# A fused cross-attention and feed-forward layer: the opening order with keys' and values' weights split apart

## The edit

The split of the keys' and values' weights becomes two steps, each with its own load semaphore. The keys' split moves ahead of the split of the embedding; the values' split comes behind the first position half. On ScalarE the normalisation goes ahead of the gates' tanh. The context tiles and the keys' weights are loaded before the first half of the positions. TensorE transposes the embedding and forms the keys before the first position tile, which goes to another bank.

```diff
-    ("ewT", 0): (0,), ...
+    ("ewT", 0): (4,), ...
...
             fetch_x(0, 0)
             fetch_x(0, 1)
+            fetch_ctx(0, 0)
+            fetch_wk()
+            fetch_ctx(0, 1)
             fetch_positions(0)
-            fetch_ctx(0, 0)
-            fetch_ctx(0, 1)
-            fetch_wkv()
+            fetch_wv()
             fetch_positions(1)
             fetch_wqo()
...
-            def wkv_upper():
-                act.wait_ge(load["wkv"], 32)
-                nc.scalar.activation(wkv_hi[:], raw_wkv, ACT.Copy).then_inc(hi_ok["wkv"], 1)
+            def wkv_upper(i):
+                act.wait_ge(load[("wk", "wv")[i]], 16)
+                c = slice(i * D, (i + 1) * D)
+                nc.scalar.activation(wkv_hi[:, :, c], raw_wkv[:, :, c], ACT.Copy).then_inc(hi_ok["wkv"], 1)
...
-            gates_and_bias()
             normalise(0, 0, 0)
             normalise(0, 0, 1)
-            exp_positions(0)
-            ewT_upper(0)
+            wkv_upper(0)
             emb_upper(0, 0)
             emb_upper(0, 1)
-            wkv_upper()
+            exp_positions(0)
+            gates_and_bias()
+            wkv_upper(1)
+            ewT_upper(0)
             wo_upper()
             wq_upper()
             exp_positions(1)
...
-            def wkv_lower():
-                dve.wait_ge(hi_ok["wkv"], 1)
-                nc.vector.tensor_tensor(wkv_lo[:], raw_wkv, wkv_hi[:], ALU.subtract).then_inc(lo_ok["wkv"], 1)
+            def wkv_lower(i):
+                dve.wait_ge(hi_ok["wkv"], i + 1)
+                c = slice(i * D, (i + 1) * D)
+                nc.vector.tensor_tensor(wkv_lo[:, :, c], raw_wkv[:, :, c], wkv_hi[:, :, c], ALU.subtract).then_inc(lo_ok["wkv"], 1)
...
             mean_variance(0, 0, 1)
-            position_max(0)
-            ewT_lower(0)
+            wkv_lower(0)
             emb_lower(0, 0)
             emb_lower(0, 1)
-            wkv_lower()
+            position_max(0)
+            wkv_lower(1)
+            ewT_lower(0)
             position_max(1)
             key_max(0, 0)
             wq_lower()
...
             def values_T(b, h):
-                pe.wait_ge(lo_ok["wkv"], 1)
+                pe.wait_ge(lo_ok["wkv"], 2)
...
-            positions_T(0)
             emb_rows(0, 0)
             emb_rows(0, 1)
             keys_T(0, 0)
             keys_T(0, 1)
+            positions_T(0)
             values_T(0, 0)
             positions_T(1)
             far_row()
```

More of the change, by code:

```diff
@@ L48 @@
 BANK = {
-    ("ewT", 0): (0,), ("embT", 0): (1, 2, 6, 2, 7, 7, 7, 5), ("embT", 1): (2, 1, 2, 1, 1, 2, 6, 0),
+    ("ewT", 0): (4,), ("embT", 0): (1, 2, 6, 2, 7, 7, 7, 5), ("embT", 1): (2, 1, 2, 1, 1, 2, 6, 0),
     ("kT", 0): (0, 0, 6, 4, 7, 3, 6, 5), ("kT", 1): (1, 1, 1, 5, 1, 0, 7, 7), ("vT", 0): (2, 4, 7, 1, 2, 4, 0, 0),
@@ L203, in flamingo_layer @@
         b1_bank, far_bank = ps[:, BANK["b1", 0][0], :], ps[:, BANK["far", 0][0], :]
-        load = {n: sem("load_" + n) for n in ("wkv", "wqo", "pos0", "pos1", "w1", "w2", "wg", "wu", "wd", "vectors1", "vectors2")}
+        load = {n: sem("load_" + n) for n in ("wk", "wv", "wqo", "pos0", "pos1", "w1", "w2", "wg", "wu", "wd", "vectors1", "vectors2")}
         zero_ok, const_ok, dve_const_ok, far_rows_ok, gates_ok, rows_ok, mask_ok, masked = (
@@ L369, in fetch, with fetch_wk, fetch_wv @@
                 sp.dma_start(dst, src).then_inc(load[name], 16)
-            def fetch_wkv():
-                fetch("wkv", raw_wkv[:, :, 0:D], wk.rearrange("(k p) n -> p k n", p=P))
-                fetch("wkv", raw_wkv[:, :, D:2 * D], wv.rearrange("(k p) n -> p k n", p=P))
+            def fetch_wk():
+                fetch("wk", raw_wkv[:, :, 0:D], wk.rearrange("(k p) n -> p k n", p=P))
+            def fetch_wv():
+                fetch("wv", raw_wkv[:, :, D:2 * D], wv.rearrange("(k p) n -> p k n", p=P))
             def fetch_wqo():
```

## What the kernel has to compute

```python
def _aft_local(emb, wq, bq, wk, bk, wv, bv, wo, bo, pos_bias):
    q = emb @ wq + bq
    k = emb @ wk + bk
    v = emb @ wv + bv
    idx = jnp.arange(T)
    mask = (jnp.abs(idx[:, None] - idx[None, :]) < S).astype(pos_bias.dtype)
    w = pos_bias * mask
    max_k = jnp.max(k, axis=1, keepdims=True)
    max_w = jnp.max(w, axis=1, keepdims=True)
    ek = jnp.exp(k - max_k)
    ew = jnp.exp(w - max_w)
    num = jnp.einsum('tj,bjd->btd', ew, ek * v)
    den = jnp.einsum('tj,bjd->btd', ew, ek)
    y = jax.nn.sigmoid(q) * num / den
    return y @ wo + bo
...
    emb = x + pos_encod        # x: the layer-normed input, pos_encod: the context
    attn = _aft_local(emb, ...)
    a = _layer_norm(attn + emb, gamma, beta)
    ff = jax.nn.relu(a @ w1 + b1) @ w2 + b2
    return _layer_norm(ff + a, gamma, beta)
...
    x = x + jnp.tanh(g_xattn[0]) * _L0_xattn_ref(_layernorm(x), ctx_1024, ...)
    x = x + jnp.tanh(g_ffn[0]) * _L0_ffn_ref(_layernorm(x), w_gate, w_up, w_down)
```

## The kernel as it stood

| | |
|---|---|
| median of 3 runs | 494.72 us (494.2 to 495.67) |
| span of the profiled execution | 494.4 us |
| TensorE busy | 476.8 us (96%) |
| VectorE busy | 424.3 us (86%) |
| ScalarE busy | 384.7 us (78%) |
| GpSimd busy | 247.4 us (50%) |
| chain that ended last | TensorE 83%, VectorE 5%, ScalarE 5%, issue 3% |

### Its profile

The page is one execution under the profiler, slowest core; times in us unless marked ns, Lnnn a source line. Parts: engine busy times, 40 slices in busy tenths (PEclk is TensorE's granted clock), DMA queues, the critical chain, the costliest instruction groups (busy, mean ns, idle before and its releaser), DMA issues.

```text
span 494.4 us, 10238 instructions
## 1 busy us (share of the span) xinstructions
PE 476.8 (96%) x3096; PEld 395.6 (80%) x3096; DVE 424.3 (86%) x1060; ACT 384.7 (78%) x715; POOL 247.4 (50%) x389
## 2 busy tenths in 40 slices
PE   8799999999999999999999999999999999999794
PEld 8588888987977978778886888778888878898553
DVE  7688888888689869999899889996999889987895
ACT  2583699886858948899579958997489867998894
POOL 7644183199122465262773493431943455468611
PEclk9897899999999999999999999999999999999989
DMA  6944205222203123202311432221312120231001
GB/s 215 264 182 129 86 6 124 42 47 86 63 6 60 40 79 97 42 25 44 118 53 24 91 114 54 38 49 33 107 32 45 38 81 13 44 89 40 1 23 65
DMA packets 64005, 34.48 MB, mean 70 GB/s; under 512 B 41936, under 2 KB 63440, under 8 KB 63952
## 3 DMA queue, kind: packets, MB, share of 16 engines
q1 hardware_dynamic: 62848, 33.83, 26.0%
q10 hardware_dynamic: 1104, 0.00, 0.1%
HBM read 20.20 MB, written 4.19 MB: 49 GB/s over the span
## 4 chain that ended last, share of the span: by engine, by line
PE 83%; DVE 5%; ACT 5%; issue 3%; POOL 2%; DMA 1%; DVEq 0%; ACTq 0%; POOLq 0%
PE ps L2567 46%; PE ps L2733 10%; PE ps L2635 8%; PE ps L2755 4%; PE ps L2586 3%; PE ps L2618 2%; PE ps L2650 2%; PE ps L2589 2%; PE ps L2575 2%; PE ps L2668 1%; PE ps L2551 1%; DVE cols L1796 1%; DMA w_bit<-place_c 1%; DVE work L1790 1%; POOL rstd L560 1%
## 5 line engine op out<-in xcount | busy, mean ns | idle before, releaser
L557 POOL TENSOR_TENSOR mv<-mv,cols 128x2 f32<-128x2 f32 x64 | 12.5, 195 | 126.3 <-DVE mv L1669 125.9
L2567 PE MATMUL ps<-w_hi,h_hi 128*128 128x256 f32 x256 | 75.4, 295 | 0.0
L2567 PE MATMUL ps<-w_lo,h_hi 128*128 128x256 f32 x256 | 71.4, 279 | 0.0
L2567 PE MATMUL ps<-w_hi,h_lo 128*128 128x256 f32 x256 | 71.3, 279 | 0.0
L954 ACT ACTIVATE h_hi<-ps,cols 128x512 fp32r<-128x512 f32 (+1 forms) x72 | 46.5, 647 | 19.8 <-PE ps L2567 15.9
L2567 PE MATMUL ps<-n1T_hi,w_hi 128*128 128x512 f32 (+1 forms) x144 | 56.4, 392 | 0.1
L1716 DVE RECIPROCAL ps<-ps 128x512 f32<-128x512 f32 x16 | 53.4, 3349 | 2.4 <-PE ps L2650 2.3
L2567 PE MATMUL ps<-n1T_hi,w_lo 128*128 128x512 f32 (+1 forms) x144 | 53.0, 368 | 0.0
L2567 PE MATMUL ps<-n1T_lo,w_hi 128*128 128x512 f32 (+1 forms) x144 | 52.8, 367 | 0.0
L2567 PEld LDWEIGHTS ps<-w_hi,h_hi 128*128 128x128 f32 x256 | 48.4, 189 | 3.7 <-issue 1.0
L1751 DVE TENSOR_TENSOR h_lo<-ps,h_hi 128x512 fp32r<-128x512 f32 (+1 forms) x72 | 43.3, 622 | 7.7 <-ACT ps L959 7.5
(11 more groups left out here) (193 smaller groups left out, 1476.4 us busy)
## 6 DMA issues: line engine op xcount, KB each, us to landing
x_in<-in_x_dram SPq DMA_DIRECT2D x16, 256.0 KB, 3.2
emb<-in_ctx_dram SPq DMA_DIRECT2D x16, 256.0 KB, 3.0
work<-in_x_dram SPq DMA_DIRECT2D x8, 512.0 KB, 3.8
out_dram<-work SPq DMA_DIRECT2D x16, 256.0 KB, 2.2
work<-in_L_xattn_w_dram SPq DMA_DIRECT2D x2, 1024.0 KB, 8.5
place_c<-in_L_ffn_w_down_dram SPq DMA_DIRECT2D x1, 1024.0 KB, 5.8
work<-in_L_ffn_w_gate_dram SPq DMA_DIRECT2D x1, 1024.0 KB, 5.9
work<-in_L_ffn_w_up_dram SPq DMA_DIRECT2D x1, 1024.0 KB, 5.5
```

The costliest lines, as they stand in the source:

```text
L2567: last = nc.tensor.matmul(dst, lhsT, rhs, start=(i == 0 and not begun), stop=(i == n - 1 and ends))
```

## Measured

Change in run time: +0.85%.

The changed kernel takes 499.8 us (median of 4 runs, 499.04 to 500.6) against 495.18 us for the kernel before beside it; the ratio is 1.0085, 95% interval 1.0063 to 1.0107, some 4.2 us more (the two medians differ by 4.6 us). The forecast was 496.2 us, slower, with a range up to 498.0. The direction was right, and the size was off by nearly three.

A forecast was written before the change was run, and what follows sets the result against it. The prediction followed VectorE's order in the opening and took TensorE as the chain from there on. A delay of 0.9 us plus 0.6 us of clock gave +1.5 us: 496.2 us, range 494.2 to 498.0.

The forecast's parts named there:

- The keys start 3.2 us sooner: Opening, TensorE: wait before the first keys product removed; it starts near 14.8 instead of 18.06 us.
- The sooner keys are worth nothing: Opening: keys product ends near 17.7 us, their maximum on VectorE comes near 23.3; the sum credits no gain.
- VectorE's chain: Opening, VectorE: second position half near 21.1 us, keys' maximum near 23.3 (2.8 us late), exponentials of keys about 25.7.
- Idle time absorbs most, and e comes 0.9 us late: VectorE after the keys' exponentials: its former idle 0.51 and 0.61 us absorb part; first low part of e 0.9 us late.
- The clock takes 0.6 of 1.7 us: TensorE's wait of some 2.4 us before the second position half: lower clock adds up to 1.7 us, 0.6 taken.
- TensorE keeps the loss to the end: After the opening: TensorE is the chain from there on and keeps the whole +1.5 us.

## Afterwards

### Why the prediction had the direction right and the size wrong

The main cause of the 4.2 us is the place of the first position half. Its mask and maximum, 2.2 us of VectorE, had run in VectorE's idle time near 8 to 11 us; the change puts them behind the low parts of the embedding, and puts the values' low part, which waits for ScalarE's exponentials, ahead of the second half. With this half's VectorE steps alone put back, the changed kernel took 497.1 us and went from 1.0085 to 1.0025 of the kernel before. With the late position half alone, the kernel before took 501.0 us, 1.0094, and this kernel had the weights still split in one step. So the rest of the change is not needed for the loss, and does not cure it. What is left with the steps put back (1.0025, interval 1.0007 to 1.0043, or 1.2 us) was not traced to a step.

**The keys start 3.2 us sooner: too much in this profile.** The forecast had them at 14.8 us; they came at 15.95 us, 2.1 us sooner than before. The embedding was ready at 12.13 us, but TensorE's warm-up ended only at 14.34 us, after 12.72 us for 88 transposes that took 11.40 us in the profile before. The forecast had no term for the warm-up. This is a matter of the single execution more than of the change: in the run with 30 transposes added before the queries, which has the same steps up to the keys, the warm-up ended at 13.01 us and the keys began at 14.62 us. The transposes ran at half their rate until 4.9 us in the profile before and in that run, and until 7.6 us in the changed kernel's, and there the trace's record of the clock begins, at full clock. With 72 transposes in the warm-up the embedding's began at 12.27 us and the kernel took 1.5 us less, a difference not clear of noise. The Trainium skill's "TensorE: Matmul & The Clock Gate", section "What's actually happening", says that a gate holds the clock low until the engine has been busy and that the moment of the switch varies from run to run; the two warm-ups agree with that. It gives half a microsecond either way for the switch; here it moved by 2.7 us.

**The sooner keys are worth nothing: right.** The product of the keys ended 3.65 us sooner (18.99 against 22.64 us), and VectorE took its first maximum at 23.85 instead of 20.57 us.

**VectorE's chain: the steps right, one of them mis-sized.** The second half was forecast near 21.1 us and came at 21.74, the keys' maximum near 23.3 and came at 23.85; both about 0.6 us late, in a profile whose warm-up ended 1.3 us later than that of the kernel before. The exponentials were forecast at 25.7 us and came at 28.05. The term of this chain that was mis-sized is the low part of the queries' weights between the two maxima, 2.79 us instead of the 0.88 us of before. It began 0.11 us after a GpSimd add of 2.35 us on SBUF data, and ended half a microsecond after it. With that add moved the same step took 0.68 us. The Trainium skill's "SBUF — State Buffer", section "Who interferes with whom", states that a VectorE instruction with two SBUF inputs and a GpSimd instruction that reads SBUF exclude each other, and the one that starts second waits for the whole of the first; 2.79 and 0.68 us agree, and so does the position mask with 3.12 us beside another add, against 0.95 us. In the changed kernel with the step moved behind the maxima instead, the exponentials started 2.4 us sooner and the kernel took 2.7 us less, which includes a clock that stayed at 1.00 under the queries.

**Idle time absorbs most, and e comes 0.9 us late: wrong, and the largest miss.** The first low part of e came 5.9 us late. (e is the exponentials of the keys and their products with the values.) The forecast followed VectorE alone and gave TensorE's queries no wait. They have one: the first queries product goes into PSUM bank 0, which holds the first half of the keys until ScalarE has read it for the last time, in the seventh of eight exponentials, behind three copies of position tiles. In the kernel before this dependence was there too:

```profile
26.58 0.38 ACT L911 ACTIVATE et<-ps,cols 128x128 f32<-128x128 f32 x1
...
27.17 0.19 PEld L2567 LDWEIGHTS ps<-embT_hi,wq_hi 128*128 128x128 f32 x1 [0.42 <-issue]
27.20 0.47 PE L2567 MATMUL ps<-embT_hi,wq_hi 128*128 128x512 f32 x1
```

The seventh exponential ends at 26.96 us and the queries start 0.24 us behind it. In the changed kernel it ends at 31.28 us, and they start 0.24 us behind it again, at 31.52. (No run gave the queries another bank.) Before, this showed as 0.42 us of idle before the weight load, because TensorE had the values and positions to do until 27.2 us. In the changed kernel the same load waits 3.40 us, TensorE is idle for 3.00 us, and the queries (31.52 against 27.20 us) inherit nearly all of the 4.46 us by which the exponentials are late. The exponentials, queries and e follow one another, and no slack is left in the row.

**The clock takes 0.6 of 1.7 us: too little, and in another place.** The forecast put the risk at TensorE's wait ahead of the second position half. The clock did fall there, to 0.75 from 22.3 to 27 us, and that was hidden by the waits behind it. What cost time came later, and was nearly the whole 1.7 us. After the idle 3 us before the queries the granted clock was 0.62 between 31.5 and 36 us, between the full 2.4 GHz and the lower 1.2 GHz, and the twelve query matmuls took 4.58 us against 3.02 us before. With 30 transposes put into the idle time the clock stayed at 1.00, the twelve took 2.93 us, and the kernel took 1.6 us less, barely clear of noise; by that the loss was not made up for later. The kernel before pays its own stretch at 0.60 under the keys, at 18 to 22.3 us, which the change does save. In both kernels the slow stretch that costs time follows an idle one of 3 us, but idle time alone does not decide it. With the queries' low part behind the maxima TensorE was busy 1.24 of 4.30 us from 18 us on and the clock stayed at 1.00, and in the kernel before it averaged 0.62 from 40 to 50 us, with TensorE busy all the time.

**TensorE keeps the loss to the end: nearly.** Of the 5.9 us at the first product with e, the spans show 4.4 at the end. One microsecond of that is a wait for a transposing DMA between 140 and 200 us in the kernel before (TensorE busy 58.92 of 60 us there, 59.90 in the changed one), which the changed one did not meet. The rest was not traced to a step.

The sum as measured in the two profiles is 4.3 us at the queries' start, plus 1.56 us of clock, less about 1.5 us given back: 4.4 us, where the forecast had 0.9 plus 0.6. Part of the 4.3 us belongs to the late warm-up of this one profile; its own time, 500.6 us, is 0.8 us above the median of the changed kernel.

What stays open: what the meetings of VectorE and GpSimd cost over the whole kernel. Moving the add freed the step but made the kernel no faster (1.0105, 1.0073 to 1.0137), since TensorE then waited 2.71 us for batch 1's embedding. And where the clock falls: each kernel has one profile, and the place and length of the slow stretches differ between them, those between 40 and 60 us too, where the opening has no step.

### What to carry to other kernels

Before moving a step to make room for a "more urgent" one, ask what it costs in its new place: the position half was free at 8 to 11 us and cost 3.0 us behind the embedding, while what it made room for, the first half of the keys' product, was ready at 17.6 us and first read at 23.85 us. When an engine's chain slips, look up who holds the PSUM banks of the work that is meant to hide it: a wait of 0.42 us before a weight load in the old profile is a dependence that turns into 3.40 us once its cause is late. Look also at which GpSimd step will run beside each VectorE step that reads two SBUF tiles after the shift.

### What the runs showed of the hardware that was not expected

- A VectorE tensor-tensor of 128x512 from SBUF took 0.68 us with GpSimd out of the way and 2.79 us when a GpSimd add of 2.35 us had begun 0.11 us before it. A 128x768 one took 0.95 and 3.12 us.
- The warm-up of 88 transposes took 11.40 us in one profile and 12.72 us in another. The rate of the transposes (11 or 12 in 2 us, then 21) doubles at 4.9 us in the first and at 7.6 us in the second. The trace's record of the clock begins at these moments; the 1.00 that the profile prints ahead of them is not a record, so it does not show the slow start.
- 30 idle-time transposes, which compute nothing, went with a kernel 1.6 us faster (barely clear of noise): the clock was 1.00 for the twelve matmuls behind them, which took 2.93 instead of 4.58 us.
- The clock did not always fall where TensorE idled: it stayed at 1.00 through a stretch with 1.24 of 4.30 us busy in one run, and averaged 0.62 in a stretch of 10 us with TensorE busy throughout in another.
